# A cross-attention block whose prologue is rewritten: first keys made in their slots, late keys and values moved into step 0

## The chip, the cores and the metric

One core of a Trainium2 chip runs the kernel. The time is the device time of one execution in microseconds (us), lower is better. TensorE (PE in the profile) multiplies and transposes, VectorE (DVE), ScalarE (ACT) and GpSimd (POOL) do the rest, SyncE (SP) mainly issues DMAs; the 16 DMA engines are shared by all queues.

## The reference

All in float32. For 16 batches of 256 rows x (128 channels) and 64 context rows, a layer norm on both, a cross attention of 16 heads of 8 channels, and an MLP:

```python
xq = layer_norm(x, qn_w, qn_b); ctx = layer_norm(context, cn_w, cn_b)
q = (xq @ q_w).reshape(B, N, H, D)                      # 16, 256, 16, 8
k, v = split((ctx @ kv_w).reshape(B, M, 2, H, D))       # M = 64
attn = einsum('bnhd,bmhd->bhnm', q, k) * D ** -0.5
attn = softmax(where(xa_mask, -max, attn))
x = x + einsum('bhnm,bmhd->bnhd', attn, v).reshape(B, N, C) @ proj_w + proj_b
h = layer_norm(x, n2_w, n2_b)
return x + gelu(h @ fc1_w + fc1_b) @ fc2_w + fc2_b      # hid = 512
```

## The kernel before

Every engine has its own program, and they meet in semaphores. Work goes in three parts: a prologue written out by hand, 16 attention steps (step i in `steps`, one per batch, several batches in flight) and 8 MLP chunks.

To keep float32 accuracy with fp32r matmuls, queries and keys are split into a high part (a rounded copy, `q_high`, `k_high` on ScalarE) and a low part (the difference, `q_low`, `k_low` on VectorE). The score matmul wants them in four slots of 32 partitions: `ks` for keys, `qs[turn]` for queries, turn = batch mod 4. DMAs reorder them there from `khl` and `qhl`: `key_slots(n)` copies 8 batches in four DMAs of 256 KB, `slots(b)` one batch in five DMAs of 128 KB, the first of which goes into `qm[turn]`. `qm` also holds zero rows (`zero_place`, copied from `km`), the scaled mask (`copy_mask`, 256 KB) and the negated row maxima.

GpSimd spreads keys over heads: `k_for_max` into `km` for the maxima, `k_slots` into `kbd` for the scores, `prepare_v` into `vbd`. TensorE makes `scores_for_max(b)` from km and qm, VectorE takes `maxima`, TensorE transposes them (L951), ScalarE copies them into qm (`mct_copied`), and only then come `scores(b)`, the exponentials into `pt` (`exps`), numerator and denominator, `quotient`, `project` and `add_residual`. In step i TensorE does scores(i), max_transposed(i+1), scores_for_max(i+2), x_transposed and project_q(i+3), numerator(i-1) and project(i-2). `scores_for_max(b, 0)` waits for km(b) and for `qm_loaded[turn]`: zero rows, mask and the high queries of batch b.

SP issues all loads, then the zero rows, key slots(0), query slots 0 and 1, masks, query slots 2, key_slots(1), query slots 3, and the rest in a hardware loop. ScalarE issues the mask copies of batches 4 to 15 at the start of a step, right behind `normalise(i+3)`, which stands behind `q_high` of the step before. `steps` is the same helper for TensorE, ScalarE and VectorE: steps 0 and 1 written out, 2 to 9 in a hardware loop (`Fori`), 10 to 14 written out again:

```python
        for i in range(2):
            step(i, i)
        loops = (B - 5) // 4
        with eng.Fori(0, loops) as t:
            for e in range(2, 6):
                step(4 * t + e, e % 4)
        for i in range(4 * loops + 2, B - 1):
            step(i, i % 4)
```

The prologue: VectorE zeroes parts of km, rsel and mc, takes bn_stats of all 8 context tiles (two batches each) and of 8 x tiles, makes variance and inverse deviation (ScalarE gives the seeds), normalises (`cn`), and scales the weights wk, wq, wv by the norm's weight. The norm's bias comes in as a column on the keys, and as a row `pb` on the projection. TensorE transposes the context, `keys(n)` makes 8 batches at once (512 columns), `values(n)` four batches in four matmuls. Late x tiles get their norm in one group of 24 in `late_start` of step 0. In the profile all plain matmuls have line L892, with the tiles in their names.

Of the kernel before, what the change touches and what calls it, by code (L numbers as in the profile page):

```python
# [42 lines left out]
G = 4  # L43
# [5 lines left out]
XC = (0, 8, 16, NT)  # L49
# [9 lines left out]
WCOLS = W2 + HID  # L59

# [5 lines left out]
def xattn_block(nc, x, ctx_in, mask, mask_t, weights, vecs, rows, ident_in, hsel_in, vsel_in,  # L66
                rsel_in, ident_m_in, out):
    stack = ExitStack()
    with stack:
# [3 lines left out]
        def sem(name):  # L73
# [17 lines left out]
        wk = sb("wk", [P, C], F32)  # L91
# [4 lines left out]
        pb = sb("pb", [P, C], F32)  # L96
        fold = sb("fold", [P, 2, P], F32)
        fcol = sb("fcol", [P, 3], F32)
# [4 lines left out]
        khl = sb("khl", [P, 2, B * M], F32R)  # L103
# [8 lines left out]
        NS, N0 = NC + NT, NC + XC[1]  # L112
# [39 lines left out]
        misc = bank[7]  # L152


        ld_w, ld_f, ld_v, ld_c, ld_k, ld_t, ld_m = (
            sem("ld_w"), sem("ld_f"), sem("ld_v"), sem("ld_c"), sem("ld_k"), sem("ld_t"), sem("ld_m"))
        ld_x = [sem(f"ld_x{n}") for n in range(3)]
        dve = sem("dve_chain")
        wfold_in, qfold_mm, wready, bfold_mm, b1_done, bv_copied, pb_mm = (
            sem("wfold_in"), sem("qfold_mm"), sem("wready"), sem("bfold_mm"), sem("b1_done"),  # L160
            sem("bv_copied"), sem("pb_mm"))
        var_ready, lnv_done, seed_ready, scales_ready = (
            sem("var_ready"), sem("lnv_done"), sem("seed_ready"), sem("scales_ready"))
        cn_ready, ct_tr, ct_ready, ct_twice, k_mm, k_hi, k_split = (
            sem("cn_ready"), sem("ct_tr"), sem("ct_ready"), sem("ct_twice"), sem("k_mm"), sem("k_hi"), sem("k_split"))
        ks_loaded = [sem(f"ks_loaded{n}") for n in range(2)]
        v_mm, v_ready, mask_ready, pb_ready = sem("v_mm"), sem("v_ready"), sem("mask_ready"), sem("pb_ready")
# [6 lines left out]
        zero_rsel, zero_km, ones_set = sem("zero_rsel"), sem("zero_km"), sem("ones_set")  # L174
# [39 lines left out]

        def steps(eng, step):
            for i in range(2):
                step(i, i)
# [11 lines left out]
        def copied_for_max(b, turn):  # L229

            return 8 * (b - turn) + 48
# [13 lines left out]
        def _(sp):  # L245
# [4 lines left out]
            sp.dma_start(ident_m[RM:P, :], ident_m_in).then_inc(ld_i, 16)  # L250
            sp.dma_start(cs[:, :, :], ctx_in.rearrange("(u e) m c -> (e m) u c", e=2)).then_inc(ld_c, 16)
            sp.dma_start(xs[:, 0:XC[1], :], xv[:, 0:XC[1], :]).then_inc(ld_x[0], 16)
            sp.dma_start(vec[:, :], vecs).then_inc(ld_v, 16)
            sp.dma_start(ident[:, :], ident_in).then_inc(ld_v, 16)
            sp.dma_start(mkw[:, :, :], mask).then_inc(ld_k, 16)
            sp.dma_start(mktw[:, :], mask_t).then_inc(ld_t, 16)
            sp.dma_start(w[:, 0:W1], weights[:, 0:W1]).then_inc(ld_w, 16)
            sp.dma_start(xs[:, XC[1]:XC[2], :], xv[:, XC[1]:XC[2], :]).then_inc(ld_x[1], 16)
            sp.dma_start(w[:, W1:WCOLS], weights[:, W1:WCOLS]).then_inc(ld_f, 16)
            sp.dma_start(xs[:, XC[2]:XC[3], :], xv[:, XC[2]:XC[3], :]).then_inc(ld_x[2], 16)  # L260

            def key_slots(n):


                cols = slice(512 * n, 512 * n + 512)
                for part, done in enumerate((k_hi, k_split)):
                    sp.wait_ge(done, n + 1)
                    for s in (part, part + 2):
                        sp.dma_start(ks[R * s:R * s + R, :, cols].bitcast(F32), khl[:, part, cols].bitcast(F32))\
                          .then_inc(ks_loaded[n], 16)  # L270

            def slots(b, turn):


                for part, done in enumerate((qhi_done, qlo_done)):
# [4 lines left out]
                    for s in range(2):  # L280
                        at = R * (2 * part + s)
# [4 lines left out]
            sp.wait_ge(zero_km, 2)  # L286

            def zero_place(turn):
                sp.dma_start(qm[turn][RX:RM, :, :].rearrange("p g n -> p (g n)").bitcast(F32),
                             km[0][RX:RM, :, :, :].rearrange("p g h m -> p (g h m)").bitcast(F32))\  # L290
                  .then_inc(qm_loaded[turn], 16)

            for b in range(2):
                zero_place(b)
            sp.wait_ge(mask_ready, 1)
            for b in range(2):
                copy_mask(sp, b, b)
            key_slots(0)
            for b in range(2, 4):
                zero_place(b)  # L300
            for b in range(2):
                slots(b, b)
            for b in range(2, 4):
                copy_mask(sp, b, b)
            slots(2, 2)
            key_slots(1)
            slots(3, 3)
            with sp.Fori(0, B // 4 - 1) as t:
                for e in range(4):
                    slots(4 * t + e + 4, e)  # L310
# [24 lines left out]
        def _(pool):  # L335
# [5 lines left out]
            pool.wait_ge(ld_f, 16)  # L341
            pool.wait_ge(ld_v, 32)
            nc.gpsimd.tensor_tensor(w1[:, :], w[:, W1:W1 + HID], vec[:, 4:5].to_broadcast([P, HID]), ALU.mult)\
                .then_inc(w1_done, 1)
# [54 lines left out]
            for n in range(3):  # L399
                pool.wait_ge(ld_x[n], 16)  # L400
# [35 lines left out]
        def _(act):  # L436
# [119 lines left out]
            def step(i, turn):  # L556
# [10 lines left out]
                for k in range(4):  # L567
                    if has(i):
                        exps(i, k, par)
# [652 lines left out]
```

## Time and profile before

| | us |
|---|---|
| median of 3 runs | 216.0 (215.51 to 217.19) |
| the profiled execution | 215.99 |
| its span in the profile | 214.2 |
| TensorE busy | 176.4 (82%) |
| VectorE, ScalarE, GpSimd busy | 129.9, 120.7, 98.1 |
| DMA moved | 23.93 MB, of which 4.32 MB read from HBM |

The span runs from the first to the last instruction of the profile. Durations of matmuls overlap, so a sum of them is more than the time they take.

### The profile page before, as it was taken

To read this page: it belongs to the slowest core of one execution; us is meant where nothing else is said; L and a number is where in the kernel's file an instruction comes from. 1 tells how busy PE (TensorE), PEld (TensorE's weight loads), DVE (VectorE), ACT (ScalarE), POOL (GpSimd) and SP (SyncE) were. 2 spreads that over 40 slices of the span, in tenths; PEclk is the share of its full clock that TensorE was granted. 3 is DMA by queue.
4 is the path that set the end of the run, shared out by engine and by line. 5 is a ranking of instruction groups with operands and counts; after the bars stand their busy time and mean duration, and the time that the engine had idled before them with its cause. 6 is when DMAs were issued, how large, how long until landed. Compare 5 with 4: busy or idle time off the path is not lost.

```text
span 214.2 us, 4526 instructions
## 1 busy us (share of the span) xinstructions
PE 176.4 (82%) x1500; PEld 146.6 (68%) x1500; DVE 129.9 (61%) x350; ACT 120.7 (56%) x245; POOL 98.1 (46%) x82
## 2 busy tenths in 40 slices
PE   0045819890699999999997898989989999999984
PEld 0033409890677778887776766866669889998884
DVE  4489836695356788677777766866768722432111
ACT  6135431773177778777776574673589753355400
POOL 5002039674098777789775785832004221022200
PEclk9999999998599999999999999999999999999999
DMA  4999998399847667875665752500000110111102
GB/s 115 233 338 233 226 213 183 94 141 125 133 121 158 132 145 140 171 166 135 125 131 132 171 122 63 117 0 0 5 0 0 52 50 8 41 49 52 49 21 77
DMA packets 26224, 23.93 MB, mean 112 GB/s; under 512 B 2320, under 2 KB 23952, under 8 KB 26208
## 3 DMA queue, kind: packets, MB, share of 16 engines
q1 hardware_dynamic: 22784, 20.28, 41.9%
q10 hardware_dynamic: 3264, 3.15, 8.0%
q0 software_dynamic: 160, 0.30, 0.9%
q8 instruction: 9, 0.15, 0.3%
q14 instruction: 7, 0.06, 0.1%
HBM read 4.32 MB, written 2.10 MB: 30 GB/s over the span
## 4 chain that ended last, share of the span: by engine, by line
PE 73%; DVE 8%; DMA 8%; issue 6%; ACT 3%; SPq 1%; POOL 1%; DVEq 0%; ACTq 0%; POOLq 0%
PE bank L892 68%; DMA ks<-khl 4%; DMA ident<-in_ident 4%; PE bank L925 2%; PE bank L951 2%; PE bank L1094 2%; DVE cn L697 1%; POOL km L355 1%; DVE stats L667 1%; DVE x L745 1%; ACT L602 1%; ACT pt L611 1%; DVE stats L762 0%; ACT xn L470 0%; DVE on L756 0%
## 5 line engine op out<-in xcount | busy, mean ns | idle before, releaser
L355 POOL TENSOR_TENSOR km<-ks,hsel 32x1024 fp32r<-32x1024 f32 x16 | 30.1, 1885 | 38.5 <-PE bank L892 25.9
L737 DVE TENSOR_REDUCE mc<-bank 128x8 f32<-128x512 f32 x64 | 40.8, 682 | 11.2 <-PE bank L892 11.2
L892 PE MATMUL bank<-km,qm 128*128 128x256 f32 x128 | 28.8, 335 | 14.7 <-issue 10.1
L552 ACT ACTIVATE pt<-bank 128x512 f32<-128x512 f32 x64 | 36.7, 597 | 5.9 <-PE bank L892 5.5
L892 PE MATMUL bank<-qs,kbd 128*128 128x256 f32 x128 | 34.7, 299 | 1.5 <-ACT vraw L532 0.6
L892 PE MATMUL bank<-qm,rsel 128*128 128x256 f32 x128 | 32.7, 283 | 0.0
L611 ACT ACTIVATE pt<-bank,b 128x512 f32<-128x512 f32 x32 | 21.8, 690 | 19.3 <-PE bank L892 19.2
L892 PEld LDWEIGHTS bank<-km,qm 128*128 128x128 f32 x128 | 20.4, 204 | 17.2 <-issue 16.2
L424 POOL TENSOR_TENSOR cs<-x,row 128x512 f32<-128x512 f32 x8 | 10.3, 1290 | 45.1 <-DVE cn L843 31.7
L892 PEld LDWEIGHTS bank<-w,pt 128*128 128x128 f32 x256 | 29.7, 192 | 1.6 <-issue 1.0
L892 PE MATMUL bank<-w,pt 128*128 128x128 f32 x256 | 29.9, 275 | 0.9 <-DVE cn L843 0.9
L363 POOL TENSOR_TENSOR kbd<-ks,hsel 128x1024 fp32r<-128x1024 f32 x16 | 30.2, 1886 | 1.0 <-PE bank L892 1.0
L892 PE MATMUL bank<-qs,w1hl 128*128 128x512 f32 x96 | 26.3, 409 | 0.8 <-DVE qs L835 0.8
L892 PEld LDWEIGHTS bank<-qs,kbd 128*128 128x128 f32 x128 | 24.6, 193 | 2.8 <-ACT vraw L532 0.8
L892 PEld LDWEIGHTS bank<-qm,rsel 128*128 128x128 f32 x128 | 24.6, 192 | 0.0
L892 PEld LDWEIGHTS bank<-qs,w1hl 128*128 128x128 f32 x96 | 16.8, 189 | 4.3 <-DVE qs L835 1.0
L745 DVE TENSOR_TENSOR x<-x,bank 128x256 f32 (+1 forms) x16 | 6.7, 421 | 17.7 <-PE bank L892 17.7
L892 PE MATMUL bank<-pt,vbd 128*32 128x256 f32 x256 | 17.1, 385 | 0.4 <-DVE on L756 0.4
L843 DVE TENSOR_TENSOR cn<-bank,cs 128x512 f32<-128x512 f32 x7 | 4.8, 692 | 20.5 <-PE bank L892 20.5
L892 PE MATMUL bank<-pt,vsel 128*32 128x256 f32 x256 | 16.8, 379 | 0.0
L470 ACT ACTIVATE xn<-xs,shift,rstd 128x128 f32<-128x128 f32 (+1 forms) x32 | 14.1, 494 | 3.4 <-DVE shift L662 2.7
L494 ACT ACTIVATE lnd<-bank 128x256 f32<-128x256 f32 x16 | 6.1, 384 | 16.4 <-PE bank L892 14.4
(92 smaller groups left out, 273.6 us busy)
## 6 DMA issues: line engine op xcount, KB each, us to landing
qs<-qhl SPq DMA_DIRECT2D x64, 128.0 KB, 3.9
qm<-maskt ACTq DMA_DIRECT2D x12, 256.0 KB, 3.9
ks<-khl SPq DMA_DIRECT2D x8, 256.0 KB, 6.9
qm<-qhl SPq DMA_DIRECT2D x16, 128.0 KB, 2.8
out<-cn SPq DMA_DIRECT2D x7, 256.0 KB, 2.3
xs<-in_x SPq DMA_DIRECT2D x2, 512.0 KB, 8.1
qm<-maskt SPq DMA_DIRECT2D x4, 256.0 KB, 6.3
cs<-in_ctx SPq DMA_DIRECT2D x1, 512.0 KB, 5.6
```

Source lines behind the costliest of these rows:

```text
L355: nc.gpsimd.tensor_tensor(km[par][0:R, :, :, :], ks[0:R, :, ds(M * b, M)].bitcast(F32).unsqueeze(2).to_broadcast([R, G, HG, M]), hsel[0:R, ...
L363: nc.gpsimd.tensor_tensor(kbd[par][:, :, :, :], ks[:, :, ds(M * b, M)].bitcast(F32).unsqueeze(2).to_broadcast([P, G, HG, M]), hsel[:, :].u ...
L424: nc.gpsimd.tensor_tensor(x1b[par][:, :, :], x1[:, ds(CH * j, CH), :], row[:, 1:2, :].to_broadcast([P, CH, C]), ALU.add).then_inc(x1b_done, 1)
L470: last = nc.scalar.activation(xn[par][:, t, :], xs[:, ds(TB * b + t, 1), :].squeeze(1), ACT.Identity, bias=shift[:, ds(NC + TB * b + t, 1) ...
L494: nc.scalar.activation(lnd[:, :], nd[:, N:2 * N], ACT.Ln).then_inc(ln_done, 1)
L552: nc.scalar.activation(pt[par][:, 2 * k:2 * k + 2, :], t_bank[k % 2][:, :].rearrange("p (j n) -> p j n", j=2), ACT.Exp, scale=SCALE).then_ ...
L611: nc.scalar.activation(gl[par][:, k, :], s_bank[k][:, :], ACT.Gelu, bias=b1[:, k:k + 1])\
L737: nc.vector.tensor_reduce(mc[par][:, t, RX + 8 * half:RX + 8 * half + 8], s_bank[k][:, :].rearrange("p (h m) -> p h m", m=M), AX.X, ALU.ma ...
L745: nc.vector.tensor_tensor(x1[:, ds(TB * b, TB), :], x1[:, ds(TB * b, TB), :], pj[:, 0:N].rearrange("p (t c) -> p t c", t=TB), ALU.subtract ...
L843: nc.vector.tensor_tensor(yo[par][:, :, :], t_bank[par][:, :].rearrange("p (t c) -> p t c", t=CH), x1b[par][:, :, :], ALU.add).then_inc(y_ ...
L892: return nc.tensor.matmul(o, lhsT, rhs, start=start, stop=stop, **kw)
L925: last = nc.tensor.transpose(misc[:, P * t:P * t + P], xn[par][:, t, :], ident[:, :])
```

## The change

- The loads come in smaller parts: two context tiles, four x tiles, the weights of q, k and v, and then the rest. vec, the identities and the masks are issued by ScalarE's queue.
- The norms of the prologue run in four groups (`XC = (0, 4, 8, 16, NT)`, `CU = 2` context tiles with the first).
- Keys of the first four batches come out of TensorE in all four slots: wk holds each group's 32 columns four times (GpSimd copies them), `keys(n, g0, g1)` makes 2 batches in four matmuls of 128 columns, `k_high` copies all 128 partitions into ks, `k_low` overwrites the last 64 with the difference. The order of the slots is high, high, low, low.
- The keys of the other 12 batches and all values are made in step 0 (`first_step`), in the bank od, and the late keys go to their slots by DMA (512 KB and 1 MB).
- The bias of the context norm is folded into the weights; the column on the keys, `pb` and its matmul go.
- The zero rows of qm are set by GpSimd, so `qm_loaded` counts 16 less.
- Queries of batches 1 and 2 are made in the bank od.
- ScalarE and VectorE have all steps written out, with no loop. TensorE keeps `steps` with step 0 replaced; SP's loop starts at batch 8, and GpSimd's at 6.

The diff, cut to its core:

```diff
-XC = (0, 8, 16, NT)
+XC = (0, 4, 8, 16, NT)
+CU = 2
@@ SP
+            sp.dma_start(cs[:, 0:CU, :], cv[:, 0:CU, :]).then_inc(ld_c[0], 16)
+            sp.dma_start(xs[:, XC[0]:XC[1], :], xv[:, XC[0]:XC[1], :]).then_inc(ld_x[0], 16)
+            sp.dma_start(w[:, 0:WP], weights[:, 0:WP]).then_inc(ld_w, 16)
+            sp.dma_start(cs[:, CU:NC, :], cv[:, CU:NC, :]).then_inc(ld_c[1], 16)
+            for n in range(1, 4):
+                sp.dma_start(xs[:, XC[n]:XC[n + 1], :], xv[:, XC[n]:XC[n + 1], :]).then_inc(ld_x[n], 16)
+            sp.dma_start(w[:, WP:WCOLS], weights[:, WP:WCOLS]).then_inc(ld_f, 16)
...
+            slots(0, 0)
+            slots(1, 1)
+            sp.wait_ge(mask_ready, 2)
+            copy_mask(sp, 2, 2)
             slots(2, 2)
-            key_slots(1)
+            copy_mask(sp, 3, 3)
+            key_slots(0, 0)
+            key_slots(0, 1)
             slots(3, 3)
-            with sp.Fori(0, B // 4 - 1) as t:
+            slots(4, 0)
+            key_slots(1, 0)
+            slots(5, 1)
+            key_slots(1, 1)
+            slots(6, 2)
+            slots(7, 3)
+            with sp.Fori(0, B // 4 - 2) as t:
@@ GpSimd
+            for turn in range(4):
+                nc.gpsimd.memset(qm[turn][RX:RM, :, :].rearrange("p g n -> p (g n)").bitcast(F32), 0.0)\
+                    .then_inc(zero_qm, 1)
+            pool.wait_ge(wready, 1)
+            nc.gpsimd.tensor_copy(wk[:, :, :].rearrange("p g (s r) -> p g s r", s=P // R),
+                                  wkn[:, :].rearrange("p (g r) -> p g r", g=G).unsqueeze(2)
+                                  .to_broadcast([P, G, P // R, R])).then_inc(wk_placed, 1)
+            nc.gpsimd.tensor_copy(wkl[:, :].rearrange("p (r g) -> p g r", g=G),
+                                  wkn[:, :].rearrange("p (g r) -> p g r", g=G)).then_inc(wk_placed, 1)
...
-            pool.wait_ge(ks_loaded[0], 64)
+            pool.wait_ge(k_split, 1)
             k_for_max(0, 0)
             k_for_max(1, 1)
             k_slots(0, 0)
@@ ScalarE
+            act.dma_start(vec[:, :], vecs).then_inc(ld_v, 16)
+            act.dma_start(ident[:, :], ident_in).then_inc(ld_e, 16)
             nc.scalar.preload_act_table_set("natural_log_exp_and_others")
+            act.dma_start(ident_m[RM:P, :], ident_m_in).then_inc(ld_i, 16)
+            act.dma_start(mkw[:, :, :], mask).then_inc(ld_k, 16)
+            act.dma_start(mktw[:, :], mask_t).then_inc(ld_t, 16)
...
+            seeds(0, 0, CU + XC[1])
+            act.wait_ge(ld_t, 16)
+            mask_scaled(mask_ready, 0, 1)
+            act.wait_ge(mask_ready, 1)
+            for b in range(2):
+                copy_mask(act, b, b)
...
+            context_copied(0)
+            act.wait_ge(scales_ready, 1)
+            normalise(0, 0)
+            context_copied(1)
+            k_high(0)
+            x_copied(0)
+            normalise(1, 1)
+            q_high(0, 0)
+            k_high(1)
+            seeds(1, CU + XC[1], NC - CU + XC[2] - XC[1])
...
+            normalise(3, 1)
+            mct_copied(0, 0)
+            mask_scaled(mask_ready, 2, B // 2)
...
+            def first_step():
+                exps(0, 0, 0)
+                context_copied(2)
+                exps(0, 1, 0)
+                context_copied(3)
+                late_k_high(0)
+                mct_copied(1, 1)
+                exps(0, 2, 0)
+                late_k_high(1)
+                x_copied(3)
+                v_copied(0)
+                exps(0, 3, 0)
+                v_copied(1)
+                q_high(3, 3)
+                seeds(2, NC + XC[2], XC[3] - XC[2])
+                v_copied(2)
+                v_copied(3)
+            first_step()
+            for i in range(1, B - 1):
+                step(i, i % 4)
-            steps(act, step)
@@ VectorE
+            for i in range(B - 1):
+                step(i, i % 4)
-            steps(v, step)
@@ TensorE
+            def first_step():
+                scores(0, 0, 0)
+                scores(0, 1, 0)
+                pe.wait_ge(mct_done, 1)
+                context_transposed(2)
+                pe.wait_ge(ct_ready, 3)
+                context_transposed(3)
+                pe.wait_ge(qlo_done, 3)
+                late_keys(0)
+                pe.wait_ge(ct_ready, 4)
+                max_transposed(1, 1)
+                scores(0, 2, 0)
+                late_keys(1)
+                for k in range(2):
+                    scores_for_max(2, k, 2)
+                pe.wait_ge(mct_done, 2)
+                x_transposed(3, 1)
+                values(0)
+                scores_for_max(2, 2, 2)
+                scores(0, 3, 0)
+                values(1)
+                project_q(3)
+                scores_for_max(2, 3, 2)
+                values(2)
+                values(3)
+                fc1_biases()
```

## Rows read from the trace of the kernel before

**Rows 1.** The page: 40 slices of the span, tenths of granted clock and DMA share.
```profile
PEclk9999999998599999999999999999999999999999
DMA  4999998399847667875665752500000110111102
```

**Rows 2.** Chain of waits in order of time: start us, us, what.
```profile
21.85 8.24 DMA ks<-khl
...
48.34 7.18 issue
...
62.72 0.22 PE bank L951 x2
...
113.24 0.22 PE bank L951 x2
113.45 1.10 issue
...
128.13 1.27 issue
...
135.67 0.22 PE bank L951 x2
```

**Rows 3.** Stages by window: us, busy of five engines, clock, DMA share, GB/s.
```profile
0.00:12.00 12.00, 0.00 (x0) 0.00 (x0) 5.75 (x25) 4.64 (x6) 3.15 (x8) 1.00 0.77 192
12.00:18.00 6.00, 3.77 (x12) 2.60 (x12) 5.83 (x28) 2.82 (x4) 1.14 (x1) 1.00 1.09 324
18.00:21.60 3.60, 2.06 (x7) 1.13 (x6) 3.36 (x15) 2.13 (x4) 0.00 (x0) 1.00 1.07 197
24.00:36.00 12.00, 7.00 (x25) 5.15 (x24) 6.95 (x23) 3.96 (x10) 5.77 (x4) 1.00 1.06 214
43.50:52.00 8.50, 4.84 (x40) 4.55 (x38) 7.78 (x19) 4.47 (x12) 5.82 (x6) 0.99 1.07 130
```

**Rows 4.** DMA issues at 46.4 to 46.6: KB each, median us to landing.
```profile
qm<-qhl SPq DMA_DIRECT2D x1, 128.0 KB, 8.9
```

**Rows 5.** Timelines of ScalarE and SP, near 97 (in loop) and 117 (written out).
```profile
97.10 0.38 ACT L485 ACTIVATE qhl<-bank 128x256 fp32r<-128x256 f32 x1
...
97.67 0.62 ACTq L207 DMA_DIRECT2D qm<-maskt  x1
...
117.19 0.62 ACTq L207 DMA_DIRECT2D qm<-maskt  x1
117.24 0.40 ACT L485 ACTIVATE qhl<-bank 128x256 fp32r<-128x256 f32 x1
...
97.51 0.55 SPq L278 DMA_DIRECT2D qm<-qhl  x1
...
117.67 0.55 SPq L278 DMA_DIRECT2D qm<-qhl  x1
```

**Rows 6.** DMA issues at 97.5, 110.07, 117.67 and 124.75: us to landing.
```profile
qm<-qhl SPq DMA_DIRECT2D x1, 128.0 KB, 2.7
...
qm<-qhl SPq DMA_DIRECT2D x1, 128.0 KB, 4.4
...
qm<-qhl SPq DMA_DIRECT2D x1, 128.0 KB, 3.9
...
qm<-qhl SPq DMA_DIRECT2D x1, 128.0 KB, 4.6
```

**Rows 7.** TensorE's timeline: the keys (two matmuls), the first scores for maxima.
```profile
16.70 2.05 PE L892 MATMUL bank<-ct,wk 128*128 128x512 f32 x2 [0.78 <-ACT ct L457]
...
32.37 2.05 PE L892 MATMUL bank<-km,qm 128*128 128x256 f32 x8 [4.53 <-POOL km L355]
```

**Rows 8.** ScalarE's timeline: the scaled mask, a context copy.
```profile
12.60 1.91 ACT L509 ACTIVATE maskt<-mktw 128x2048 fp32r<-128x2048 uint8 x1 [2.40 <-DMA mktw<-in_mask_t]
15.96 0.60 ACT L457 ACTIVATE ct<-bank 128x512 f32<-128x512 f32 x1 [1.46 <-PE bank L905]
```

**Rows 9.** GpSimd's timeline: km of batches 0 and 1.
```profile
30.23 3.74 POOL L355 TENSOR_TENSOR km<-ks,hsel 32x1024 fp32r<-32x1024 f32 x2 [12.65 <-DMA ks<-khl]
```

More of the change, by code:

```diff
@@ L59, with context_col, x_col @@
 WCOLS = W2 + HID
+def context_col(u):
+    return u if u < CU else XC[1] + u
+def x_col(t):
+    return CU + t if isinstance(t, int) and t < XC[1] else NC + t
 def ds(start, size):
@@ L210, in copy_mask, with home, key_cols @@
                 .then_inc(qm_loaded[turn], 16)
+        def home(b):
+            return od if isinstance(b, int) and b in (1, 2) else misc
+        def key_cols(n):
+            return slice(0, 4 * M) if n == 0 else slice(4 * M, KL)
         def steps(eng, step):
-            for i in range(2):
-                step(i, i)
+            step(1, 1)
             loops = (B - 5) // 4
@@ L256, in _ @@
[L256 to L270, printed above, removed]
+            cv = ctx_in.rearrange("(u e) m c -> (e m) u c", e=2)
@@ L272, in slots, with key_slots @@
+            def key_slots(n, part):
+                cols = key_cols(n)
+                sp.wait_ge(kl_hi if part == 0 else kl_split, n + 1)
+                for t in range(2):
+                    at = R * (2 * part + t)
+                    sp.dma_start(ks[at:at + R, :, 2 * CU * M + cols.start:2 * CU * M + cols.stop].bitcast(F32),
+                                 khl[:, part, cols].bitcast(F32)).then_inc(ks_loaded[n], 16)
             def slots(b, turn):
@@ L557, in step @@
                 par = turn % 2
-                early = isinstance(i, int) and i == 0
-                late = isinstance(i, int) and i == 1
-                if has(i + 3) and not early and not late:
+                if i == 5:
+                    act.wait_ge(scales_ready, 4)
+                if has(i + 3) and i >= 2:
                     normalise(i + 3, 1 - par)
@@ L906, in context_transposed, with keys, late_keys @@
                 last.then_inc(ct_tr, 1)
-            def keys(n):
+            def keys(n, g0, g1):
                 pe.wait_ge(ct_ready, n + 1)
-                mm(s_bank[n][:, :], wk[:, :], ct[:, 8 * n:8 * n + 8, 0, :], True, True).then_inc(k_mm, 1)
+                for g in range(g0, g1):
+                    last = mm(s_bank[n][:, P * g:P * g + P], wk[:, g, :], ct[:, 2 * n:2 * n + 2, 0, :], True, True)
+                if g1 == G:
+                    last.then_inc(k_mm, 1)
+            def late_keys(n):
+                cols, first = key_cols(n), 4 if n == 0 else 8
+                pe.wait_ge(ct_ready, 3 + n)
+                wait(pe, kl_split, n)
+                mm(od[:, 0:cols.stop - cols.start], wkl[:, :], ct[:, first:2 * first, 0, :], True, True)\
+                    .then_inc(kl_mm, 1)
@@ L1072, in step @@
                     denominator(i - 1, 1 - par, 1)
-                if isinstance(i, int) and i == 0:
-                    fc1_biases()
-                if has(i + 3) and not (isinstance(i, int) and i == 0):
+                if has(i + 3):
                     pe.wait_ge(qlo_done, i + 4)
```

381 lines of the change are left out of this document (191 added, 190 removed).

## The prediction

> **What bounds the kernel now.** The page's slices come first [rows 1]: TensorE has nothing in the first two and is full from slice 11 on, while the DMA engines are full from slice 3 to 9; the clock falls once, where TensorE waits. Then the chain of waits [rows 2], in three stages. (a) The prologue: the chain runs through the copy of the first keys into their slots (8.24 us), and the first scores-for-maxima start only at 32.37 [rows 7]. (b) Steps 0 and 1, with one hole of 7.18 us at 48.34, called "issue". It is a DMA: the copy of query high parts of batch 3 into qm was issued at 46.49 and landed 8.9 us later [rows 4], at 55.4, when TensorE goes on. Four late key copies of 256 KB stood before it in SP's queue. (c) From step 2 on TensorE sets the time. A mark in each step is the transpose of the maxima, chain line L951: 62.72 in step 2, 113.24 in step 10, 135.67 in step 13. So steps 2 to 9 take (113.24 - 62.72) / 8 = 6.32 us each, steps 10 to 12 (135.67 - 113.24) / 3 = 7.48 us, with a hole such as the 1.10 us at 113.45 in each. Stage (c) and the MLP behind it have the same work in both kernels.
>
> **Why steps 10 to 12 are slower.** They are the ones written out behind the hardware loop. In the loop ScalarE issues the next mask copy 0.57 us after q_high begins (97.10, 97.67), and SP's copy of qhl goes ahead of it, at 97.51. Written out, the mask copy (117.19) stands 0.48 us ahead of SP's (117.67) [rows 5]. The 128 KB on which the next scores-for-maxima wait then land in 4.4, 3.9 and 4.6 us, not in 2.7 [rows 6]: 110.07 + 4.4 = 114.5, and TensorE resumes at 114.56.
> The Trainium skill (DMA: Bandwidth & Descriptors, Queues, rings and completion order) says that each DMA engine takes turns between the queue rows it has work for, packet by packet. By fair turns the copy would lose only the time of an equal share of the mask; the rows show two to three times that. The measurement decides.
>
> **The change, part by part.**
> *Loops to straight code.* ScalarE's and VectorE's steps are written out from 1 to 14; PE's and SP's loops stay. That puts the mask copy ahead in steps 2 to 9 too. Price by the chain: 8 x (7.48 - 6.32) = +9.3 us. Bounds: 0 if the order of issue stays as in the loop; 8 x 1.5 = 12 at 1.5 each, the longest hole of 1.27 [rows 2] and the 0.2 us of matmul that the chain counts before it.
>
> *Start of the scores.* What must be there: keys in slots, km(0), qm(0) loaded. Keys: vec comes by ScalarE's queue, two context tiles and four x tiles first, so the first group's stats can end near 7 us. ScalarE spreads the identity until about 8 (3.0 us of work, and it waits for a later ident_m), seeds at 8.5, the first context tile at 9.4, its transpose, its copy at 10.7 (behind two mask-copy issues on ScalarE's queue). keys(0) are four matmuls of 128 columns, the same columns as one of 512 in 2 us (2.05 for its two passes [rows 7]), so 12.7; k_high and k_low 0.7 each, 14.1; km(0) 1.87 [rows 9], 16.0. The unseen POOL work (four memsets of 32x1024, two copies) ends between 7 and 13 by the nearest rows (half of and equal to km's 1.87 us each); even the upper end puts km(0) at 19.4. The memsets take 512 KB of zero copies out of SP's queue; the folded bias takes out the two one-column matmuls, pb and its addition, none of which is on the chain.
> Queries: x_transposed, project_q and q_high end near 15.7, and SP issues qm(0). But it stands behind all loads in SP's queue, 4.31 MB in all kinds, and beside the two mask copies, 0.52 MB. The stages give 192 GB/s until 12 us (2.30 MB), 324 after, 197 once small SBUF copies prevail [rows 3]. So 12 + 2.01/0.324 = 18.2, + 0.52/0.2 = 20.8, and qm(0) at 21.0. Bounds: 19 (masks wholly beside the loads) and 23.5 (197 GB/s from 18 on with 128 KB before it late). The DMA is last, not the keys. Term A: 21.0 - 32.4 = -11.4 us. Hidden by this: the whole key path, with 5 us to spare, and the POOL work.
>
> *From the first scores to the mark of step 2.* Before: 62.72 - 32.37 = 30.35 us. Out of it go the hole of 7.18 and some 1.3 us that the matmuls behind it lost at half clock, 1.2 GHz (the 5 in PEclk, about a slice long, the work of a step's half [rows 1]): -8.5. In come the late context's six transposes and two late key matmuls on TensorE, about 1.5 us each. Values move in from the same stretch, so at nothing. And in come waits, since step 0 is now a chain between TensorE and ScalarE through one bank (od): mask_scaled of 1536 columns before the first exponential, 1.91 x 1536/2048 = 1.4 us [rows 8]; the doubled context copy, 1024 columns, 1.0 instead of 0.6 [rows 8]; k_high and k_low of the late keys before values(0); and values(2), values(3) and fc1_biases each behind a copy of 0.6 with nothing between. Walking the three queues instruction by instruction I get: first scores 21.0 to 23, scores(1) maxima 27.5 (TensorE as slow as at 32.37 before, 2.05 us for 8 [rows 7], though the profile has its clock as granted there), step 0 from 27.5, context copies 31 and 32.2, values(0) 35.5, values(3) 41.8, step 1 from 43.3, step 2 from 49.4, mark at 50.6. That is 29.6 us: 30.35 - 8.5 + 3.0 + 4.8 of waits. Term B: -0.8. Bounds: -5 if the waits overlap well, +3 if ping-pong costs twice what I have.
> The norms in four groups are a few more short VectorE instructions, in time in which it waits for maxima.
>
> *Late keys.* 12 batches by DMA in 1.5 MB, no longer 2 MB: 512 KB in step 0, when nothing in the queue is urgent (qm(3) is issued near 39 and needed at 44), then 512 KB each behind the query slots of batches 4 and 5. A step carries 0.9 MB anyway; 1.4 MB in 7.5 us is 187 GB/s, under the 214 of one full stretch and over the 130 of the one with the late keys [rows 3]. Bounds 0 and 3.5, value +1.0 (between the two rates).
>
> **The sum.** The profiled execution took 215.99 with a span of 214.2 and agrees with the median of 216.0. -11.4 - 0.8 + 9.3 + 1.0 = -1.9, so 214.1 us: most of what the prologue gains is given back by the mask copies. Own range of this case: 209.5 to 218.5.
>
> **Rivals.**
> 1. *The straight code costs nothing.* Mask copies keep their place, or gain from code without branches, so steps 2 to 9 hold 6.3 us: 216.0 - 11.4 - 0.8 + 1.0 = 204.8. For it: the three slow steps are also those of TensorE's written-out code, so something else may be theirs. Against: the landing of the copy meets the resumption of TensorE within 0.1 us, and the order of issue flips just there. The Trainium skill (Runtime: NRT & Kernel Launch, Instruction fetch mechanics) has it that taken branches cause fetch stalls and that kernels therefore prefer full unrolling; the trace has the looped steps the faster ones. Chance 0.17.
> 2. *Slower: the late key copies back up.* In steps 2 and 3 each 512 KB at 130 GB/s is 3.9 us on top of 0.9 MB at 205 (4.4 us) and so 8.3 us in a step of 7.5; if 5 us or more backs up in front of qm(5) or qm(6), TensorE also falls to half clock as it did behind the hole, and the old 8.5 us return: 214.1 - 1.0 + 8.5 = 221.6. It decides from about 5 us of backlog. For it: the same copies made the hole before. Against: they are now two parcels, each behind the slots of its batch. Chance 0.11.
> 3. *The loads eat the prologue's gain.* TensorE waits for qm(0) as long as rates and mask copies have it, 23.5, and step 0's chain is 2 us longer: 214.1 + 2.5 + 2 = 218.6 at its end, near 217 in its middle, no difference. For it: 1 MB of x and the late weights need not be there so early, yet stand ahead. Chance 0.17.
> The forecast keeps 0.55.
>
> **Numbers.** A measurement of this kernel tells about 1% from nothing, so 213.8 and 218.2 are the edges. Faster: all of rival 1 and just over half of the forecast's share, 0.17 + 0.31 = 0.48. Slower: rival 2, and the upper tails of rival 3 and of the forecast, 0.11 + 0.11 = 0.22. Same: 0.30. The range takes in most of rival 1 and leaves out rival 2: 204.5 to 219.5.
>
> **What would show it.** In the changed profile: first scores-for-maxima near 21 us, released by the landing of qm<-qhl, with km made by 16 to 19; the chain through DMA loads, no ks copy on it; step 0 near 16 us long; no hole of 7 us; the mark of step 2 near 50.6; then steps 2 to 12 at 7.4 to 7.5 us, with mask copies issued before SP's and qm<-qhl landing in about 4.3 us. Steps at 6.3 us would prove the price of the straight code wrong; a first score before 19 or after 24 the load sum; a hole in step 2 or 3 and a 5 in PEclk there would be rival 2.

## The result, and the profile after

The changed kernel takes 224.19 us (median of 4 runs, 221.8 to 225.55) against 216.59 of the kernel before beside it: a ratio of 1.031 [1.018, 1.043]. It is slower; whether by more than 2% the interval leaves open; the forecast was 214.1, and its range ended at 219.5. The profiled execution took 224.13 us with a span of 222.2, so it stands for the runs. All ratios take the fast runs of a kernel alone, while the medians take all; the profiles of experiments 4 (223.77) and 9 (215.78, its longest) are of slow runs, and that of 15 (207.54) is of its shortest.

Everything below goes by the mark of a step, the transpose of the maxima (`bank<-ident,mc`, L951 before, L1047 after).

| start of | before | predicted | after |
|---|---|---|---|
| first scores for maxima | 32.37 | 21.0 | 25.94 |
| mark of step 2 | 62.55 | 50.6 | 57.68 |
| mark of step 10 | 113.07 | 111.4 | 121.76 |
| step 10 to the end of the span | 101.1 | 101.1 | 100.4 |

("Predicted" for step 10 is 50.6 + 50.5 of steps + 9.3 + 1.0. The table has the start of the mark in the timeline, the prediction that of the chain, 0.2 later.) So 4.9 us are gained at step 2 where 12 were forecast, and 13.6 are lost in the eight steps behind it where 10.3 were. The MLP is as it was.

The steps from mark 2 to mark 10 one by one:

| | 2 | 3 | 4 | 5 | 6 | 7 | 8 | 9 |
|---|---|---|---|---|---|---|---|---|
| before | 6.42 | 6.29 | 6.28 | 6.29 | 6.39 | 6.28 | 6.29 | 6.28 |
| after | 7.71 | 8.03 | 11.04 | 8.29 | 7.24 | 7.17 | 7.44 | 7.16 |

The last four are ordinary steps: 7.25 in the mean, 0.94 more than the 6.31 of before. Eight times that is 7.5 us, the term of the mask copies. The remaining 6.1 us lie in steps 2 to 5, above all in step 4.

The page's slices of the changed kernel (5.55 us each; compare [rows 1]):

```profile
PEclk9998558999999997999999999999999999999999
DMA  4999386323899642634564366310000101111102
GB/s 121 258 285 221 106 182 148 97 71 96 211 184 159 139 115 53 164 91 98 145 165 105 85 145 165 100 23 0 3 0 0 49 11 38 47 47 48 48 12 84
```

Slices are counted from 0. TensorE has half the granted clock in slices 4 and 5 (22 to 33 us), behind a stretch of 6.18 us in which it stood idle (to 25.28); the DMA engines have their gap in slices 7 to 9 (39 to 55 us) and are at eight and nine tenths again from 55 to 72 us.

**The start.** From the chain of waits in order of time (start, us, what; compare [rows 2]):

```profile
2.97 9.16 DMA mktw<-in_mask_t
...
14.67 2.06 PE bank L980 x8
16.75 0.61 ACT ks L504
17.38 0.69 DVE ks L793
18.11 0.88 DVE stats L740 x4
19.02 3.02 DVE sa L705
22.12 1.80 DVE sd L707
...
24.75 0.21 ACT rseed L489
24.96 0.28 ACT xt L529
25.28 2.50 PE bank L980 x8
```

The chain begins with ScalarE, which is late: it waits for the small identity `ident_m` until 8.54, its seeds come at 11.51 and not at 8.5, the mask lands at 12.13, and the first context copy, forecast for 10.7, starts at 14.05. Behind the keys comes a norm: `sa` is an addition of 128x10 numbers and takes 3.02 us. VectorE's and GpSimd's timelines (start, us, engine, line, operation, out<-in, count) have the reason:

```profile
19.02 3.02 DVE L705 TENSOR_TENSOR sa<-stats 128x10 f32<-128x10 f32 x1
21.96 0.17 DVE L706 TENSOR_TENSOR mean<-stats 128x10 f32<-128x10 f32 x1
22.05 1.87 DVE L707 TENSOR_TENSOR sd<-stats 128x10 f32<-128x10 f32 x1
```

```profile
18.26 3.74 POOL L373 TENSOR_TENSOR km<-ks,hsel 32x1024 fp32r<-32x1024 f32 x2 [6.23 <-DVE ks L793]
21.97 1.91 POOL L381 TENSOR_TENSOR kbd<-ks,hsel 128x1024 fp32r<-128x1024 f32 x1
```

`sa` ends as the two km products end (18.26 + 3.74 = 22.00), `sd` as kbd ends (23.88). Between the two, at 21.96, `mean` of the same kind and size passes in 0.17 us. VectorE's instruction with two inputs in SBUF stands still for as long as GpSimd's products run. The Trainium skill (SBUF — State Buffer, Who interferes with whom and Summary: rules for kernel authors) has it so: a VectorE instruction with two SBUF inputs contends with a GpSimd instruction that reads SBUF, and the one that issues second blocks fully until the first finishes. By that rule, the trace agrees that they contend: the 64 reductions of the maxima, which read PSUM, take 673 to 692 ns each, wherever a product runs. It differs in the length, since `sa` stood through two products. Two inputs are not the only case: `allm` of 128x8, with one tensor as input, takes 1.17 us at 46.75 beside a kbd product, and 0.17 in experiment 10 (at 36.40), where none runs. Behind the held instructions wait, in this order, the seeds (24.75), the copy of the transpose of batch 1 on ScalarE (24.96), project_q(1) (25.28), and in TensorE's queue the first scores at 25.94. The other way in ends at the same time: qm(0) is issued at 18.89 and lands 6.1 us later, at 25.0, 4.2 us after the 20.8 of the load sum. The issue itself had been forecast for 15.7.

**Step 4.** The same hold, once more, from the two timelines:

```profile
79.21 0.40 DVE L717 SCALAR_TENSOR_TENSOR sa<-var,rseed 128x16 f32<-128x16 f32 x1
79.64 2.44 DVE L718 TENSOR_TENSOR sq<-sa,rseed 128x16 f32<-128x16 f32 x1
82.11 0.65 DVE L719 SCALAR_TENSOR_TENSOR rstd<-sq,rseed 128x16 f32<-128x16 f32 x1
82.79 0.17 DVE L728 TENSOR_TENSOR rstd<-rstd,allm 128x16 f32<-128x16 f32 x1
```

```profile
77.63 1.88 POOL L373 TENSOR_TENSOR km<-ks,hsel 32x1024 fp32r<-32x1024 f32 x1 [2.95 <-PE bank L980]
79.48 1.88 POOL L381 TENSOR_TENSOR kbd<-ks,hsel 128x1024 fp32r<-128x1024 f32 x1
...
82.01 0.71 POOL L367 TENSOR_TENSOR x<-xs,row 128x256 f32<-128x256 f32 x1
```

Three small instructions take 3.49 us instead of some 0.5. ScalarE's normalise(8) waits for them (until 83.42), and its exponentials of step 5 stand behind that. TensorE's timeline has the idle time in brackets:

```profile
84.46 0.41 PE L1047 MATMUL bank<-ident,mc 128*128 128x128 f32 x2 [2.79 <-DVE x L821]
```

Behind this idle time 8 matmuls of step 5 take 2.15 us, where they take 1.21 in an ordinary step, so the clock adds to it.

**Steps 3 and 4, the late keys.** From the chain: the copies of the high queries in steps 3, 4 and 7.

```profile
62.40 4.68 DMA qm<-qhl
...
70.42 4.75 DMA qm<-qhl
...
97.00 3.81 DMA qm<-qhl
```

In steps 3 and 4, with two late key copies ahead of each in SP's queue, they take some 0.7 us longer to land than in steps 6 to 9 (4.20, 3.81, 4.11 and 3.79).

### The profile page after: what moved, and what is told of

It is laid out like the page before. It is cut to its first block, busy times and chain, and to the rows that moved or that the text cites. A ratio compares the mean times of both kernels' runs of the same rounds, so it can differ in the third digit from the quotient of the medians.

```text
span 222.2 us, 4397 instructions
## 1 busy us (share of the span) xinstructions
PE 180.2 (81%) x1512; PEld 148.3 (67%) x1512; DVE 144.4 (65%) x370; ACT 122.3 (55%) x251; POOL 102.3 (46%) x88
## 4 chain that ended last, share of the span: by engine, by line
PE 52%; DMA 17%; DVE 14%; ACT 10%; issue 4%; ACTq 2%; DVEq 0%
PE bank L980 48%; DMA qm<-qhl 13%; DMA mktw<-in_mask_t 4%; ACT pt L597 3%; ACTq L221 2%; DVE sa L705 2%; ACT xt L529 1%; PE bank L1207 1%; PE bank L1021 1%; DVE sq L718 1%; DVE mc L813 1%; DVE stats L740 1%; ACT ct L496 1%; DVE var L711 1%; DVE sd L707 1%
## 5 line engine op out<-in xcount | busy, mean ns | idle before, releaser
L980 PE MATMUL bank<-km,qm 128*128 128x256 f32 x128 | 30.5, 348 | 9.6 <-DMA qm<-qhl 7.3
L980 PE MATMUL bank<-qs,kbd 128*128 128x256 f32 x128 | 35.3, 303 | 1.0 <-DVE x L821 0.5
L980 PE MATMUL bank<-qm,rsel 128*128 128x256 f32 x128 | 33.4, 288 | 0.0
L455 POOL TENSOR_TENSOR cs<-x,row 128x512 f32<-128x512 f32 x8 | 10.3, 1288 | 45.1 <-DVE cn L931 31.7
L980 PEld LDWEIGHTS bank<-km,qm 128*128 128x128 f32 x128 | 21.5, 211 | 13.7 <-issue 12.4
L980 PEld LDWEIGHTS bank<-qm,rsel 128*128 128x128 f32 x128 | 25.2, 197 | 0.0
L397 POOL TENSOR_TENSOR vbd<-vraw,vsel 128x256 f32<-128x256 f32 x16 | 11.5, 719 | 14.0 <-ACT vraw L561 9.3
L821 DVE TENSOR_TENSOR x<-x,bank 128x256 f32<-128x256 f32 x16 | 6.7, 420 | 16.0 <-PE bank L980 16.0
L980 PE MATMUL bank<-xt,wq 128*128 128x256 f32 x32 | 11.7, 450 | 6.7 <-ACT xt L529 6.7
L522 ACT ACTIVATE xn<-xs,shift,rstd 128x128 f32<-128x128 f32 x32 | 14.1, 498 | 5.2 <-DVE shift L730 5.1
## 6 DMA issues: line engine op xcount, KB each, us to landing
w<-in_weights SPq DMA_DIRECT2D x1, 576.0 KB, 13.6
```

The lines of the kernel that those rows point to most:

```text
L397: nc.gpsimd.tensor_tensor(vbd[par][:, :, :, :], vraw[:, ds(b, 1), :].rearrange("p o (q r) -> p (o q) r", q=G).unsqueeze(2) .to_broadcast([ ...
L455: nc.gpsimd.tensor_tensor(x1b[par][:, :, :], x1[:, ds(CH * j, CH), :], row[:, 1:2, :].to_broadcast([P, CH, C]), ALU.add).then_inc(x1b_done, 1)
L522: last = nc.scalar.activation(xn[par][:, t, :], xs[:, ds(TB * b + t, 1), :].squeeze(1), ACT.Identity, bias=shift[:, ds(x_col(TB * b + t), ...
L821: nc.vector.tensor_tensor(x1[:, ds(TB * b, TB), :], x1[:, ds(TB * b, TB), :], pj[:, 0:N].rearrange("p (t c) -> p t c", t=TB), ALU.subtract ...
L980: return nc.tensor.matmul(o, lhsT, rhs, start=start, stop=stop, **kw)
```

## The experiments

Each begins as a theory on one of the four amounts: the mask copies (7.5), steps 2 to 5 (6.1), the start (4.9 late), and step 0.

**1 and 2: the order of the mask copies, in the kernel before.** The first writes out ScalarE's steps alone, the second adds one wait to that.

```diff
-            steps(act, step)
+            for i in range(B - 1):
+                step(i, i % 4)
```
```diff
                     normalise(i + 3, 1 - par)
+                    act.wait_ge(xn_done, i + 4)
                     mask_copied(i + 3, (turn + 3) % 4)
```

Expected of the first:

> The kernel before, with only ScalarE's steps written out. Theory (order of issue of the mask copy): each of steps 2 to 9 loses what 10 to 12 lost, 0.9 to 1.2 us, so 7 to 9.5 us slower than before (223 to 226), with the mask copy issued before SP's and qm<-qhl landing in about 4.3 us. Rival (the slow steps come from TensorE's or VectorE's written-out code): within 1 us of before.

Measured: 223.65 us, 1.035 [1.028, 1.041]. Expected of the second:

> As the run before it, with one wait: ScalarE issues the mask copy only once the rows of that step are normalised (xn_done), about 0.9 us after q_high. Theory: all steps 2 to 12 at 6.3 us, so 3 to 4 us faster than before (212 to 213.5), since 10 to 12 are mended as well. Rival (straight code itself costs): 218 or more.

Measured: 212.38 us, 0.982 [0.975, 0.989]. The steps 2 to 9 are 7.24 us in the first and 6.33 in the second, and steps 10 to 12, written out in all kernels, fall from 7.48 to 6.25. The timeline of ScalarE, then that of SP, without the wait:

```profile
88.32 0.60 ACTq L207 DMA_DIRECT2D qm<-maskt  x1
88.37 0.41 ACT L485 ACTIVATE qhl<-bank 128x256 fp32r<-128x256 f32 x1
```

```profile
88.81 0.60 SPq L278 DMA_DIRECT2D qm<-qhl  x1
```

and the same two with it:

```profile
95.41 0.41 ACT L485 ACTIVATE qhl<-bank 128x256 fp32r<-128x256 f32 x1
96.60 0.60 ACTq L207 DMA_DIRECT2D qm<-maskt  x1
```

```profile
95.84 0.55 SPq L278 DMA_DIRECT2D qm<-qhl  x1
```

ScalarE issues the mask copy 0.05 us before its own q_high runs (88.32, 88.37), though q_high and the two activations of normalise stand ahead of it in the program: the issue of a DMA is not held back by the activations queued in front. Where it has the lead over SP's 128 KB, these land in 4.2 us, and TensorE waits for them. A wait on the normalised rows puts it 0.76 us behind SP's issue, and they land in 2.8 us. One edit to ScalarE's program alone thus makes the kernel before 3.5% slower, and one wait makes it 1.8% faster than it was.

**3: the same wait in the changed kernel** (steps 2 to 12).

> The changed kernel with the same wait in steps 2 to 12. Theory: 11 steps gain 0.9 each, the mark of step 13 comes 8 to 11 us earlier, so 213 to 216; steps 4 and 5 keep their extra. Rival (after's slow steps are the late keys' traffic or the norms): under 4 us of gain.

Measured: 219.18 us, 1.013 [1.007, 1.018], 5 us less than the changed kernel by the medians and 3.9 by the ratios, so less than the 8 to 11 of the theory. Steps 6 to 9 are 6.26, but step 3 went from 8.03 to 11.78. Its chain in order of time:

```profile
59.67 7.10 DMA qm<-qhl
...
67.00 2.07 PE bank L981 x8
```

The slots of batch 5 are issued at 59.67, right behind two key copies of 256 KB (57.39), and take 7.10 us to land; TensorE then runs at half clock (2.07 us for 8 matmuls, 1.21 in the next step). This is rival 2 of the prediction. In the changed kernel the same copy lands in 4.68 us, as above; that its longer steps leave the late keys more time is the reading, argued from the two.

**4 and 6: the fourth norm group moved.** The fourth (4) makes its scales one step earlier; the sixth (6) adds to experiment 5 below, with the scales behind the quotient of step 4.

> The changed kernel with the norms of the last 16 x tiles one step earlier (stats and variance in step 2, seeds in step 3, deviations and scales at the end of step 3). Theory (VectorE's two-input instructions are held while GpSimd makes km and kbd in step 4, and x tiles 8 and on wait for them): step 4 from 11.0 to about 7.4 us and step 5 from 8.3 to 7.4, 4 to 5 us faster (219 to 220.5). Rival (step 4 is long for another reason, as fetch or DMA): no gain.

> As the run before it, and the last group's inverse deviations and scales stand behind the quotient of step 4 and ahead of its maxima, at a time when GpSimd is idle; their seeds stand ahead of x_copied, and the last stats in steps 1 and 2. Theory (VectorE held by GpSimd's km and kbd): those six instructions take 0.2 us each, not 4.6 in all, step 4 is 6.3 to 7 us and step 5 too, 4 to 5 us faster than the run before it (209.5 to 211.5). Rival (the order on ScalarE or the clock makes step 4 long): within 1 us of it.

Measured: 223.45 us, 1.024 [1.014, 1.034], and 218.08 us, 1.007 [1.002, 1.012]; both missed. In 4 step 3 is 14.0 and step 4 6.2; in 6 step 4 is 13.7 us. The small instructions met another product wherever they were put (1.82 and 1.27 us; 1.98, 2.45 and 0.66). Moving them by themselves does not help, since GpSimd is busy in most of a step. The long steps are not holds alone: in 4 the wait is followed by 44 matmuls in 6.15 us, at about half the granted clock.

**5: mask wait, and the late keys of images 8 to 15 singly**, one copy of 256 KB behind each of the slots 4 to 7.

```diff
             slots(4, 0)
-            key_slots(1, 0)
+            key_slots(1, 0, 0, 1)
             slots(5, 1)
-            key_slots(1, 1)
+            key_slots(1, 0, 1, 2)
             slots(6, 2)
+            key_slots(1, 1, 0, 1)
             slots(7, 3)
+            key_slots(1, 1, 1, 2)
```

> The changed kernel with the late mask copy, and with the second late-key traffic (four DMAs of 256 KB) issued one behind the query slots of each of batches 4, 5, 6, 7, no longer two behind 4 and two behind 5. Theory (late keys back up in front of the high queries of batch 5): the hole of step 3 goes, step 3 from 11.8 to 6.5 to 7.5 us, so 214 to 215.5. Rival (the hole has another cause): 219, as with the late mask copy alone.

Measured: 216.17 us, 1.000 [0.996, 1.004]. Step 3 is 8.31 us rather than 11.78: the late-key traffic had cost 3.5 us there. The expected 6.5 to 7.5 it did not reach; what is left is, as read in fourteen below, the norm group's.

**9: experiment 5, and GpSimd waits for the scales** before km(7), so that no product of its own runs beside them.

```diff
                 project_bias(first)
+                if isinstance(first, int) and first == 4:
+                    pool.wait_ge(scales_ready, 4)
                 prepare(first + 2, 0)
```

> As the run with late mask copy and single key copies, and GpSimd waits ahead of km(7) until VectorE has done the scales of the last group (scales_ready 4), so that nothing of GpSimd runs beside them. Theory (GpSimd's instructions hold VectorE's two-input ones): the six instructions of the group take 0.2 us each, not 4.2 in all, though GpSimd's km(7) comes 3 us later; step 4 from 10.45 to 6.3 to 7, step 5 from 9.4 to 6.3 to 7, so 5 to 6 us faster than that run (210 to 211.5). Rival (GpSimd is not what holds them, or its delay costs as much): 215 or more.

Measured: 213.40 us, 0.990 [0.983, 0.997]. VectorE's and GpSimd's timelines:

```profile
81.41 0.16 DVE L722 SCALAR_TENSOR_TENSOR sa<-var,rseed 128x16 f32<-128x16 f32 x1
81.61 0.17 DVE L723 TENSOR_TENSOR sq<-sa,rseed 128x16 f32<-128x16 f32 x1
```

```profile
82.70 1.88 POOL L375 TENSOR_TENSOR km<-ks,hsel 32x1024 fp32r<-32x1024 f32 x1 [5.73 <-DVE shift L735]
```

These two and the `rstd` behind them take 0.51 us in sum, not 3.49 as in the changed kernel, and steps 4 and 5 together 15.1 us rather than experiment 5's 19.9. Eleven, with the same wait, has 15.2 there. That shows the hold: its only edit is to put off the product. The gain is 2.8 us by the medians and 2.1 by the ratios, half of what was expected or less: steps 4 and 5 stay 1.2 to 1.3 us over 6.3 without any hold. The profile's longer step 3 (9.99 us) is not read, since eleven has 8.46 in it.

**7, 8 and 10: the start.** Seven takes the second norm group ahead of k_low(0), so that it is done when GpSimd starts; eight also moves the last 16 x tiles and the late weights behind the first two slots; ten gives the third group the same treatment as the second.

```diff
-            for n in range(1, 4):
+            for n in range(1, 3):
                 sp.dma_start(xs[:, XC[n]:XC[n + 1], :], ...)
-            sp.dma_start(w[:, WP:WCOLS], ...)
             slots(0, 0)
             slots(1, 1)
+            sp.dma_start(w[:, WP:WCOLS], ...)
+            sp.dma_start(xs[:, XC[3]:XC[4], :], ...)
```

> The changed kernel with stats, variance, seeds and scales of the second norm group ahead of the first keys' low part, so before GpSimd starts km. Theory (VectorE held by GpSimd from 19 to 24): the variance instructions take 0.2 us each; the first scores for maxima come when qm(0) has landed, 25.1, not 25.9, and the four project_q behind each other come earlier; 1 to 3 us faster. Rival (that stall alone made the late start): first scores at 21 to 22, 5 us faster.

> As the run before it, and the last 16 x tiles and the late weights are loaded behind the query slots of batches 0 and 1, no longer ahead of them. Theory (both held the start: loads ahead in SP's queue, and VectorE): first scores at 20.5 to 22.5, 3 to 5 us faster than the run before it, less what the loads then take from the copies of batches 2 and 3. Rival (the landing of qm(0) isn't set by the loads): first scores still near 25.

> The kernel with the second group early and late loads, and now the third group early too: its stats in VectorE's idle time before the first maxima, variance, scales and seeds in step 0 ahead of GpSimd's restart. Theory (step 0 and 1 are long because this group stands on the chain and is held by km(3) and kbd(2)): the mark of step 1 from 47.3 to 42 to 44.5, and 3 to 5 us faster than that run (215.5 to 217.5). Rival (the copies of values between TensorE and ScalarE set step 0): under 1.5 us.

Measured: 224.98 us for seven (no interval), so not the 1 to 3 us less that were expected; 220.72, 1.023 [1.015, 1.031] for eight; 219.73, 1.022 [1.014, 1.030] for ten. Seven: the variance instructions take 0.17 us each, and yet the first scores come at 24.62 rather than 25.94, now behind the landing of qm(0), 6.2 us after its issue at 18.29. Eight, the chain in order of time:

```profile
19.11 0.39 ACT qhl L538
19.52 2.93 DMA qm<-qhl
...
22.58 2.05 PE bank L981 x8
```

The same 128 KB land in 2.93 us, and the scores start at 22.58. Both waits of the start were real and lay beside each other; the loads ahead in SP's queue set the landing. The mark of step 2 then stands at 54.26, 3.4 earlier than in the changed kernel; the time falls by 3.5 us by the medians and 1.7 by the ratios. Ten gave 1.0 us more by the medians and 0.1 by the ratios, not the expected gain: its rival held. With the third group out of the way, TensorE still waits in step 0 for ScalarE's copies of the values out of the one bank, twice 0.69 us in turns of 1.85:

```profile
42.37 1.16 PE L980 MATMUL bank<-wv,ct 128*128 128x128 f32 x8 [0.69 <-ACT vraw L562]
```

**11: all of these together** (mask wait, single key copies, GpSimd's wait, both norm groups early, loads late).

> All together: second and third group early, late loads behind the first slots, late mask copy, single key copies, GpSimd's wait. By the sum of the single gains (-4 start, -4 step 0, -8 masks and keys, -5 last group): 203 to 206, so 5% faster than the kernel before. Rival (the gains overlap, because the DMA queue backs up when the steps are short): 209 or more.

Measured: 212.14 us, 0.983 [0.976, 0.989]. This is the rival's case (209 or more), not the 203 to 206 of the sum of gains. The gains overlap: step 6 is now 10.1 us, because the last key copy lands at 84.16 and km(8) waits for it.

**12 to 15: what the late key copies cost.** These 1 MB in four copies are issued together behind slots 3 in twelve, by GpSimd on its own queue in thirteen, and not at all in fourteen; fifteen is eleven with each single copy one step earlier. Fourteen sets the late keys in the slots to zero, so its time is that of the kernel without 1 MB of copies.

```diff
             slots(3, 3)
+            key_slots(1, 0)
+            key_slots(1, 1)
             slots(4, 0)
-            key_slots(1, 0, 0, 1)
             ...
```

> As e11, but the second late key copies (1 MB in four transfers of 256 KB, sent singly behind the slots of 4, 5, 6 and 7 in e11) are issued together right behind the slots of 3, at about 45 us, where the DMA engines of e11 stand nearly idle from 47.5 to 52 us. Theory (what is left over 6.3 us a step in e11 is DMA queues that the late keys fill: step 3 8.46, step 6 10.1, and part of steps 4 and 5 at 7.6): marks of steps 2 to 9 at 6.3 to 6.8 us each but for one step that a held VectorE makes 1 us longer, mark of step 10 at 105 to 108 rather than 113.0, time 204 to 208. Rival (1 MB at 45 us delays the slots and the mask copy of 4 by as much as it saves later): step 2 or 3 at 9 to 11 us, km(8) no longer late in step 6, time 209 to 212.

> As e12, with the second late key copies (1 MB) issued by POOL on its own queue, at about 36 us, where it is idle until 39. If order within SP's queue is what makes qm(4) land 9 us after its issue in e12, that landing is 3 to 5 us and every step of 2 to 6 is 6.3 to 7.6 us: time 204 to 208. If the DMA engines themselves are full (each key copy takes their time from any queue), one step still waits for a landing of 6 us or more, mostly that of qs or qm of 3 or the mask copy of 4, and the time is 210 to 216.

> As e12, but the second late key copies are left out: the late keys of images 8 to 15 in the slots are zeros, set by POOL at about 29 us, so this gives the time without 1 MB of copies and not the reference's output. If these copies are what makes steps 2 to 5 longer than 6.3 us beyond the norm group, step 3 falls to 6.3 to 6.8 us, steps 4 and 5 to 6.3 to 7.6, time 203 to 207, and the difference to e12 (9 to 13 us) is the price of the copies there. If the time stays above 211, the copies are not the cause and the queue is filled by something else (mask copies and slots by themselves).

> As e11, with each single 256 KB copy of the late keys one step earlier (behind the slots of 3, 4, 5 and 6 rather than of 4, 5, 6 and 7). If a parcel is hidden beside the loop's own 1 MB a step of slots and mask copies, only the late last landing of e11 goes: step 6 6.3 to 7.6 us rather than 10.1, step 3 8.5 or less, time 208.5 to 210. If each parcel costs its share of the DMA engines' time wherever it goes, steps 2 to 4 grow by what step 6 loses, time 211.5 to 214.

| | us | ratio [interval] | steps 2 to 6 |
|---|---|---|---|
| 11, singly behind slots 4 to 7 | 212.14 | 0.983 [0.976, 0.989] | 6.47 8.46 7.61 7.61 10.10 |
| 12, together behind slots 3 | 216.06 | 0.999 [0.995, 1.003] | 15.30 8.32 7.48 7.60 6.27 |
| 13, together, GpSimd's queue | 216.74 | 1.005 [1.001, 1.010] | 6.42 8.31 7.50 7.60 6.27 |
| 14, left out | 209.64 | 0.972 [0.966, 0.978] | 6.47 8.31 7.48 7.61 6.27 |
| 15, singly behind slots 3 to 6 | 211.34 | 0.978 [0.971, 0.985] | 6.48 8.42 7.61 7.60 6.37 |

The theory of twelve fell. Its rival held in kind, but the step is 15.3 us where the rival had 9 to 11, and the time 216.06 where it had 209 to 212. Its chain in order of time, and then thirteen's:

```profile
50.26 9.24 DMA qm<-qhl
...
59.63 2.07 PE bank L983 x8
```

```profile
47.65 0.43 PE bank L1053 x2
48.08 7.01 issue
55.09 2.04 PE bank L986 x8
```

In thirteen the hole is in step 1 (mark to mark 15.10 us), before the steps of the table. The 128 KB of batch 3 take 13.8 us to land there. Order within SP's queue is not the cause, since another queue has the same hole. The windows (us; busy time and count of PE, PEld, DVE, ACT, POOL; granted clock, DMA share, GB/s) of twelve, thirteen and fourteen:

```profile
50.00:59.00 9.00, 3.22 (x42) 2.05 (x42) 4.27 (x13) 3.77 (x9) 4.58 (x4) 0.96 1.08 147
```

```profile
44.00:55.00 11.00, 3.46 (x18) 3.06 (x18) 0.16 (x1) 3.01 (x6) 1.96 (x3) 0.57 1.05 132
```

```profile
50.00:59.00 9.00, 8.72 (x90) 6.87 (x94) 7.26 (x19) 8.10 (x20) 6.47 (x5) 1.00 0.63 133
```

With the key copies all 16 DMA engines are busy the whole time (1.08, 1.05) at 147 and 132 GB/s; without them 133 GB/s leave over a third of their time free. The copies thus cost 8.8 us in one step when they go together (15.30 - 6.47) and some 6 us of the time (ratios 0.999 and 0.972). Singly and early, in fifteen, the ratio is 0.006 over fourteen's, some 1.4 us, less than the intervals tell apart. Fifteen's step 6 is 3.7 us shorter than eleven's, as expected; the ratios show 0.9 of it, within their intervals, and 211.34 lies between the two cases expected. Fourteen itself, at 209.64, stays above the 203 to 207 expected: what it leaves over, 8.31, 7.48 and 7.61 us in steps 3 to 5, is no key copy. VectorE's timeline in its step 3:

```profile
61.65 0.86 DVE L745 BATCH_NORM_STATS2 stats<-xs 128x6 f32<-128x128 f32 x4
62.42 1.21 DVE L727 TENSOR_REDUCE allm<-mkw 128x16 f32<-128x1024 uint8 x1
63.66 0.40 DVE L728 TENSOR_SCALAR allm<-allm 128x16 f32<-128x16 f32 x1
...
64.95 1.21 DVE L837 SCALAR_TENSOR_TENSOR on<-dr,nr 128x256 f32<-128x256 f32 x1
```

and in an ordinary step of experiment 2:

```profile
72.95 0.42 DVE L747 TENSOR_TENSOR x<-x,bank 128x256 f32 x1 [1.29 <-PE bank L894]
...
74.81 0.42 DVE L758 SCALAR_TENSOR_TENSOR on<-dr,nr 128x256 f32<-128x256 f32 x1
```

VectorE has 1.29 us to spare in a step. Group four puts 0.86 + 1.21 + 0.40 into it, and `on` is 0.79 longer beside a product: 3.26 - 1.29 = 1.97, and the step is 8.31 - 6.27 = 2.04 us longer. Steps 4 and 5 add 1.2 and 1.3, where the rest of the group's work stands, with GpSimd's wait for it: 4.6 us in the three. That all of it is the group's is argued from the trace; no run leaves the group out.

Two, nine, eleven and fifteen each beat both kernels, with intervals below 1, though none of the intervals lies wholly beyond 2%. Two does it by two edits to ScalarE's program.

## Why the prediction was wrong

**Term A, the start, -11.4: measured -6.4.** Two steps failed. The load sum had qm(0) landed at 20.8; it was 25.0. The late weights, 576 KB issued at 11.04, landed at 24.6, and eight shows that the loads ahead in the queue cost 2.5 us of it: with those of no urgency behind, 22.45. The rest goes with the issue, at 18.89 and not 15.7, since ScalarE's work in front of both paths ran some 3 us late. The keys were late by the same and did lie hidden: km of both batches ends at 22.0, 3 us ahead of the landing. What was not hidden is the second norm group. The sum put it at nothing, as "a few more short VectorE instructions, in time in which it waits for maxima". It stood where GpSimd made km and kbd, for 4.9 us instead of 0.34 (`sa` and `sd`), in front of x_copied(1). VectorE's timeline of before had the case already, beside kbd:

```profile
47.63 1.81 DVE L649 SCALAR_TENSOR_TENSOR sa<-var,rseed 128x24 f32<-128x24 f32 x1
```

**Term B, first scores to mark 2, -0.8: measured 31.74 us against the 30.18 of before by the same marks, +1.6.** The walk missed the holds (six cn of 3.94 us beside a kbd product, where four take 1.11 in before; norm group three from 42.4 to 47.9 beside a km and a kbd product). And the sum took out 1.3 us of half clock behind the old hole, while TensorE has half the clock at 22 to 33 us now. In ten, with group three moved, the same stretch takes 30.91 us (21.91 to 52.82), still over the 29.6 forecast, so the holds of that group are not all of it; how the rest divides between clock, cn and the waits through od stays open.

**The mask copies, +9.3: the mechanism held, the size was 7.5.** One to three show it in both kernels. The price of 1.16 us a step came from steps 10 to 12 of before (7.60, 7.08, 7.76); the ordinary step of the changed kernel loses 0.94. Rival 1, no cost, is refuted.

**The late keys, +1.0: some 1.5, and a term was missing beside it.** Steps 2 to 5 lost 6.1 us. The two late landings of steps 3 and 4 are 1.5 us of it (4.68 and 4.75 less 3.98 in the mean of steps 6 to 9). The greater part lies in steps 4 and 5, behind the fourth norm group, which stands nowhere in the sum: TensorE idles 2.79 us for it and goes on at a lower clock, nine takes 4.8 us out of steps 4 and 5, and fourteen has 4.6 us left over in its shorter steps 3 to 5 without a hold of the small instructions. The rate argument for the keys (187 GB/s needed, 214 possible) took its upper rate from 24 to 36 us, where the first key copies end at 30.09 [rows 2] and masks run beside. With late key copies the engines are full at 132 to 147 GB/s, where 130 had been the lower row [rows 3]. Rival 2 had that mechanism, and it appears in three as soon as the steps are short, at 3.5 us; in the changed kernel itself it does not decide.

**The sum anew**, by marks: -6.4 + 1.6 + 7.5 + 6.1 - 0.7 (behind step 10) = +8.1, and the profiled executions differ by 224.13 - 215.99 = 8.1. So the forecast's two negative terms came out as -4.9 instead of -12.2, and its positive ones as 13.6 instead of 10.3. One reading was off without a consequence: the prediction calls the DMA engines full from slice 3 to 9, where slice 7 has three tenths [rows 1].

## What to carry to other kernels

Price a small VectorE instruction on SBUF by what GpSimd does at that time, not by its size: a 0.17 us instruction cost up to 3.02 here. The cure was a wait on GpSimd (nine) or, where there is a time without products, to put the instructions there (seven). Judge DMA room by the busy share of the engines under the same kind of copy, since 132 to 147 GB/s with key copies among them left none and 133 without them a third, and send what is not urgent in parcels behind what is. When a loop is written out, look at which DMA is issued first in each step and, if it is the one that nobody needs yet, give it a wait.

## What was not expected of the hardware

A hold outlasts one GpSimd instruction: `sa` at 19.02 stood until the second of two products in a row ended (22.00), so 3.02 us for one held instruction where a product takes 1.88. Not every one does: `var` at 44.24 was done when km ended at 46.03, with kbd right behind. ScalarE's DMA issue overtakes activations queued before it (88.32 against 88.37 in one). And a wait can make a kernel faster: the two waits of two and nine, which add no work, gave 11.3 us (223.65 to 212.38) and 2.8 us (216.17 to 213.40; 2.1 by the ratios).
